# Target attention on one core: keys come in one load a round, two spread tiles, weights placed inside TensorE's turn

**Profile.** One profiled execution on the slowest core, in us unless ns is written; L12 is line 12 of the kernel. 1 busy time (PEld: TensorE's weight loads), 2 busy tenths in 40 slices (PEclk: granted clock), 3 DMA queues, 4 the chain that ended last, 5 costly groups with the idle time before them and its releaser, 6 DMA issues.

```text
span 505.8 us, 15504 instructions
## 1 busy us (share of the span) xinstructions
PE 238.9 (47%) x6751; PEld 212.1 (42%) x6751; DVE 393.8 (78%) x129; ACT 79.8 (16%) x295; POOL 308.4 (61%) x99
## 2 busy tenths in 40 slices
PE   2026354545735465145534355534355434455377
PEld 1015343544634465144533245433354433445366
DVE  1997898777887777998959778796878959779743
ACT  1031030302103021030212111021210212102021
POOL 1616777555776555957395573947739387483920
PEclk9999597666566666576766967678585675757597
DMA  8999999999999999999999999999999999999995
GB/s 347 416 431 426 429 434 430 428 421 429 431 441 423 423 427 423 415 408 434 435 436 422 422 429 431 439 427 426 421 432 432 434 426 419 433 427 440 417 425 219
DMA packets 17429, 212.52 MB, mean 420 GB/s; under 512 B 4080, under 2 KB 4240, under 8 KB 5264
## 3 DMA queue, kind: packets, MB, share of 16 engines
q1 hardware_dynamic: 14912, 211.77, 98.5%
q10 hardware_dynamic: 2512, 0.69, 0.6%
HBM read 211.93 MB, written 0.52 MB: 420 GB/s over the span
## 4 chain that ended last, share of the span: by engine, by line
DMA 48%; DVE 22%; issue 12%; PE 10%; POOL 4%; SPq 2%; ACT 1%; POOLq 0%; DVEq 0%
DMA key<-in_r_item_keys 24%; DMA value<-in_r_item_values 24%; DVE dots L279 15%; PE cross L495 7%; DVE key L274 7%; POOL key L210 4%; PE placed_ps L480 1%; PE mixed_ps L504 1%; SPq L147 1%; PE query L449 1%; SPq L136 0%; SPq L154 0%; ACT weights L361 0%; SPq L197 0%; ACT crossed L368 0%
## 5 line engine op out<-in xcount | busy, mean ns | idle before, releaser
L495 PE MATMUL cross<-value,spread 128*32 128x64 f32 x6400 | 164.3, 285 | 176.3 <-issue 74.5
L279 DVE TENSOR_REDUCE dots<-key 128x100 f32<-128x6400 f32 x32 | 218.2, 6820 | 18.1 <-POOL key L210 17.3
L495 PEld LDWEIGHTS cross<-value,spread 128*32 128x32 f32 x6400 | 152.7, 154 | 185.3 <-issue 164.6
L220 POOL TENSOR_TENSOR spread<-weights,own 128x1600 f32<-128x1600 f32 x60 | 171.7, 2884 | 74.2 <-ACT weights L361 74.2
L274 DVE TENSOR_TENSOR key<-key,query 128x4480 f32<-128x4480 f32 x32 | 154.3, 4821 | 75.7 <-DMA key<-in_r_item_keys 66.2
L210 POOL TENSOR_TENSOR key<-key,query_sb 128x1920 f32<-128x1920 f32 x32 | 136.4, 4263 | 100.0 <-DMA key<-in_r_item_keys 89.8
L368 ACT COPY crossed<-cross 128x64 f32<-128x64 f32 x64 | 13.1, 213 | 225.7 <-PE cross L495 225.5
L350 ACT ACTIVATE exps_sb<-scores,shift 32x200 f32<-32x200 f32 x64 | 29.4, 459 | 70.8 <-DVE recip L268 62.8
L480 PE MATMUL placed_ps<-exps_sb,place 128*128 128x200 f32 x128 | 32.6, 409 | 12.8 <-ACT exps_sb L350 9.3
L480 PEld LDWEIGHTS placed_ps<-exps_sb,place 128*128 128x128 f32 x128 | 26.9, 233 | 14.3 <-ACT exps_sb L350 9.5
L449 PE MATMUL query<-w_query,target_r 64*128 64x64 f32 x36 | 12.0, 434 | 40.8 <-DVE key L274 40.1
(11 more groups left out here) (32 smaller groups left out, 38.8 us busy)
## 6 DMA issues: line engine op xcount, KB each, us to landing
value<-in_r_item_values SPq DMA_DIRECT2D x63, 1600.0 KB, 21.8
key<-in_r_item_keys SPq DMA_DIRECT2D x31, 3200.0 KB, 17.1
key<-in_r_item_keys SPq DMA_DIRECT2D x4, 800.0 KB, 7.1
mask_raw<-in_r_mask SPq DMA_DIRECT2D x1, 1600.0 KB, 20.0
value<-in_r_item_values SPq DMA_DIRECT2D x1, 768.0 KB, 11.7
out<-out_sb ACTq DMA_DIRECT2D x16, 32.0 KB, 8.5
value<-in_r_item_values SPq DMA_DIRECT2D x1, 512.0 KB, 12.3
target_sb<-in_r_target_key SPq DMA_DIRECT2D x1, 384.0 KB, 19.9
```

The source lines that it names most:

```text
L220: nc.gpsimd.tensor_tensor(spread[:, t, :, :], weights[:, t, :].unsqueeze(2).to_broadcast([P, LI, TB]), own[:, :].unsqueeze(1).to_broadcast ...
L279: nc.vector.tensor_reduce(out=dots[:, c * CI:(c + 1) * CI], in_=key_sb[c][:, :, :], axis=AX.X, op=ALU.add).then_inc(summed, 1)
L495: last = nc.tensor.matmul(cross[t % 2][q:q + TB, 0:D], spread[:, t, i, :], value_sb[t][:, i * D:(i + 1) * D], start=(i < COLS), stop=(i >= ...
```

**Starting point.**

| what | before |
|---|---|
| time, median of 3 runs | 507.64 us |
| time of the profiled execution | 507.89 us |
| span of the profile | 505.8 us |
| moved by DMA | 212.52 MB, mean 420 GB/s |
| VectorE busy | 393.8 us (78%): sums 218.2 (32 x 6820 ns), products 154.3 (32 x 4821 ns) |
| GpSimd busy | 308.4 us (61%): spreads 171.7 (60 x 2884 ns), products 136.4 (32 x 4263 ns) |
| TensorE busy | 238.9 us (47%) |
| chain that ended last | DMA 48%, VectorE 22%, issue 12%, TensorE 10%, GpSimd 4% |

**Reference program.**

```python
q = target_key @ W_target.T
k = jnp.einsum('bld,ed->ble', item_keys, W_item)
v = jnp.einsum('bld,ed->ble', item_values, W_value)
scores = jnp.einsum('bd,bld->bl', q, k) / scaler
scores = scores + -100000000.0 * (1.0 - mask.astype(scores.dtype))
w = jax.nn.softmax(scores, axis=1)
return jnp.einsum('bl,bld->bd', w, v)
```

**Modification.** Each of two key tiles now holds a whole round of 200 items, and most rounds come in one load of 51200 B a partition; rounds 0, 14 and 15 still come in two chunks. A load of keys for round r + 2 waits for both sums of round r. The order of the loads becomes keys, then value tiles 2 and 3 of one round, then tiles 0 and 1 of the next. To make room, there are two spread tiles in place of four, and small start-up tensors lie in the last value tile. TensorE places the next round's weights after value tile 1 of the round, not ahead of the round; ScalarE's order follows. GpSimd multiplies both halves of a round's keys and then spreads the four weight tiles of the round before.

```diff
-    KEY_PIECES = [(0, 25), (25, 50), (50, 75), (75, 100)]
+    KEY_BUFS = 2
+    SPREAD_BUFS = 2
...
-        key_sb = [sb(f"key{c}", [P, CI, D]) for c in range(CHUNKS)]
+        key_sb = [sb(f"key{b}", [P, L, D]) for b in range(KEY_BUFS)]
...
-        spread = sb("spread", [P, RT, LI, TB])
+        spread = sb("spread", [P, SPREAD_BUFS, LI, TB])
...
+            def load_keys(r, b, free=True):
+
+                if free:
+                    sp.wait_ge(summed, CHUNKS * (r - 1))
+                sp.dma_start(key_sb[b][:, :, :].rearrange("p i d -> p (i d)"), keys_v[r]).then_inc(keys_in[b], 16)
+
+            def load_key_chunks(r, b, free=True):
+                for c in range(CHUNKS):
+                    if free:
+                        sp.wait_ge(summed, CHUNKS * (r - 2) + c + 1)
+                    sp.dma_start(key_sb[b][:, c * CI:(c + 1) * CI, :].rearrange("p i d -> p (i d)"),
+                                 keys_v[r, :, c * CI * D:(c + 1) * CI * D]).then_inc(
+                                     (keys_in if c else first_keys_in)[b], 16)
...
+            def between(r, first=False):
+
+                load_values(r, 2, first)
+                load_values(r, 3, first)
+                load_values(r + 1, 0, False)
+                load_values(r + 1, 1, False)
...
+            load_key_chunks(0, 0, free=False)
...
+            load_keys(1, 1, free=False)
             load_values(0, 0, True)
-            load_keys(1, 0, False)
             load_values(0, 1, True)
...
+            load_keys(2, 0)
+
+            sp.wait_ge(own_ready, 1)
+            sp.wait_ge(fold_ready, 1)
+            sp.wait_ge(folded, 1)
+            sp.wait_ge(turned_wv, 1)
+            sp.wait_ge(turned_target, len(TURNS))
+            between(0, first=True)
+            with sp.Fori(1, ROUNDS // 2 - 2) as h:
+                load_keys(2 * h + 1, 1)
+                between(2 * h - 1)
+                load_keys(2 * h + 2, 0)
+                between(2 * h)
             last = ROUNDS - 1
...
+            load_keys(last - 2, 1)
+            between(last - 4)
+
+            load_key_chunks(last - 1, 0)
+            between(last - 3)
+            load_key_chunks(last, 1)
+            between(last - 2)
+            load_values(last - 1, 2, False)
+            load_values(last - 1, 3, False)
             for t in range(RT - 1):
                 load_values(last, t, False)
...
+            def spread_weights(r, first=False):
 
                 pool.wait_ge(weights_ready, r + 2)
...
+                    if not (first and t < SPREAD_BUFS):
+                        pool.wait_ge(cross_ready, RT * r + t - 1)
...
+            with pool.Fori(1, ROUNDS // 2 - 1) as h:
+                whole(2 * h, 0, h + 1)
+                spread_weights(2 * h - 1)
+                whole(2 * h + 1, 1, h + 1)
+                spread_weights(2 * h)
...
+            place_weights(0)
             with pe.Fori(0, ROUNDS) as r:
-                place_weights(r)
+                cross_products(r, 0)
                 project_last(r)
-                cross_products(r, 0)
+
+                pe.wait_ge(multiplied, CHUNKS * (r + 2))
+                make_query(r + 2)
                 cross_products(r, 1)
                 pick(r, 0)
-
-                pe.wait_ge(multiplied, CHUNKS * (r + 2))
-                make_query(r + 2)
+                place_weights(r + 1)
                 cross_products(r, 2)
                 pick(r, 1)
```

More of the change, by code:

```diff
@@ L34, in target_attention @@
     HEAD = 4
-    SHIFT = 5
+    DIRECT = 2
     WR = 4
@@ L40, in target_attention @@
     MASKED = 100000000.0
-    assert COLS * TB == P and RT * TB == P and RT * LI <= 512 and ROUNDS * P == B
-    keys_v = keys.rearrange("(q r) (c i) d -> r c q (i d)", r=ROUNDS, c=CHUNKS)
+    assert KEY_BUFS == SPREAD_BUFS == 2 and COLS * TB == P and RT * TB == P and RT * LI <= 512 and ROUNDS * P == B
+    keys_v = keys.rearrange("(q r) i d -> r q (i d)", r=ROUNDS)
     values_v = values.rearrange("(q r) (o i) d -> r q o (i d)", r=ROUNDS, o=PARTS)
@@ L77, in target_attention @@
         out_sb = sb("out_sb", [P, D])
-        target_sb = sb("target_sb", [P, ROUNDS, D])
         target_r = sb("target_r", [D, P])
[L80 to L83, removed]
+        target_t = sb("target_t", [D, (ROUNDS - DIRECT) * P])
         w_query = sb("w_query", [D, D])
         wv_t = sb("wv_t", [D, D])
-        ident = sb("ident", [P, P])
         own = sb("own", [P, TB])
@@ L90, in target_attention @@
         place = sb("place", [P, PARTS, P])
+        n0 = ROUNDS * D
+        n1 = n0 + WR * D
+        n2 = n1 + WR * D
+        n3 = n2 + D
+        target_sb = value_sb[RT - 1][:, 0:n0].rearrange("p (r d) -> p r d", d=D)
+        wt_sb = value_sb[RT - 1][0:D // WR, n0:n1].rearrange("p (x d) -> p x d", d=D)
+        wi_sb = value_sb[RT - 1][0:D // WR, n1:n2].rearrange("p (x d) -> p x d", d=D)
+        wv_sb = value_sb[RT - 1][0:D, n2:n3]
+        ident = value_sb[RT - 1][:, n3:n3 + P]
         query, placed_ps = ps("query"), ps("placed_ps")
@@ L97, in target_attention @@
         mask_ps = turn[1]
-        keys_in = [sem(f"keys_in{c}") for c in range(CHUNKS)]
+        keys_in = [sem(f"keys_in{b}") for b in range(KEY_BUFS)]
+        first_keys_in = [sem(f"first_keys_in{b}") for b in range(KEY_BUFS)]
         values_in = [sem(f"values_in{t}") for t in range(RT)]
-        key_pieces_in = sem("key_pieces_in")
         rest_in = [sem(f"rest_in{n}") for n in range(1, len(VALUE_PIECES))]
@@ L157, in _ @@
+            load_key_chunks(0, 0, free=False)
             sp.dma_start(mask_raw[:, :, :], mask_v).then_inc(mask_in, 16)
-            sp.dma_start(wv_sb[:, :], w_value).then_inc(wv_in, 16)
+            sp.dma_start(wv_sb, w_value).then_inc(wv_in, 16)
             sp.dma_start(target_sb[:, HEAD:, :], target_v[:, HEAD:, :]).then_inc(target_rest_in, 16)
+            load_keys(1, 1, free=False)
             load_values(0, 0, True)
-            load_keys(1, 0, False)
             load_values(0, 1, True)
-            load_values(0, 2, True)
@@ L164, in _ @@
[L164 to L187, removed]
-            last = ROUNDS - 1
-            load_keys(last, 1, False)
@@ L190, in _ @@
-            for t in range(RT):
-                load_values(last - 1, t, False)
+            load_keys(2, 0)
[10 more added lines that the diff above has]
+                between(2 * h)
@@ L201, in _ @@
         def _(pool):
-            nc.gpsimd.memset(ident[:, :], 0.0).then_inc(ident_zero, 1)
+            nc.gpsimd.memset(ident, 0.0).then_inc(ident_zero, 1)
             pool.wait_ge(ident_zero, 1)
-            nc.gpsimd.affine_select(out=ident[:, :], in_=ident[:, :], compare_op=ALU.not_equal, fill=1.0,
+            nc.gpsimd.affine_select(out=ident, in_=ident, compare_op=ALU.not_equal, fill=1.0,
                                     base=0, pattern=[[-1, P]], channel_multiplier=1).then_inc(ident_ready, 1)
@@ L206, in _, with multiply @@
             nc.gpsimd.memset(exps_sb[:, :, :, :], 0.0).then_inc(exps_clear, 1)
-            def multiply(r, c):
+            def multiply(r, b, c):
                 pool.wait_ge(query_copied, r + 1)
[L210 to L215, removed]
-                pool.wait_ge(weights_ready, r + 2)
[L218 to L222, removed]
@@ L224, in body @@
-            def body(r, first, ahead):
-                pool.wait_ge(keys_in[0], 16 * (r + 1))
-                multiply(r + 1, 0)
-                for t in range(RT):
[L229 to L237, removed]
@@ L238, in _, with whole @@
-            pool.wait_ge(own_ready, 1)
[L239 to L242, removed]
+                items = key_sb[b][:, c * CI:c * CI + PI, :]
+                nc.gpsimd.tensor_tensor(items, items, query_sb[:, :].unsqueeze(1).to_broadcast([P, PI, D]),
+                                        ALU.mult).then_inc(first_multiplied, 1)
+            def whole(r, b, nth):
+                pool.wait_ge(keys_in[b], 16 * nth)
+                for c in range(CHUNKS):
+                    multiply(r, b, c)
@@ new lines, in chunks @@
+            def chunks(r, b, nth, parted):
+                pool.wait_ge(first_keys_in[b], 16 * parted)
+                multiply(r, b, 0)
+                pool.wait_ge(keys_in[b], 16 * nth)
+                multiply(r, b, 1)
+            def spread_weights(r, first=False):
+                pool.wait_ge(weights_ready, r + 2)
+                for t in range(RT):
+                    if not (first and t < SPREAD_BUFS):
+                        pool.wait_ge(cross_ready, RT * r + t - 1)
+                    nc.gpsimd.tensor_tensor(
+                        spread[:, t % SPREAD_BUFS, :, :], weights[:, t, :].unsqueeze(2).to_broadcast([P, LI, TB]),
+                        own[:, :].unsqueeze(1).to_broadcast([P, LI, TB]), ALU.mult).then_inc(spread_ready[t], 1)
@@ new lines, in _ @@
+            chunks(0, 0, 1, 1)
+            pool.wait_ge(own_ready, 1)
+            whole(1, 1, 1)
+            spread_weights(0, first=True)
+            with pool.Fori(1, ROUNDS // 2 - 1) as h:
```

(98 more changed lines are left out.)

**Estimate beforehand.** The prediction took the loads to bound the kernel: 507.6 - 4.8 (fewer packets) - 1 (fuller queue) = about 502 us, taken as 502.8 because the fixed cost rested on one round; range 499 to 508 us.

**Effect.** New time over old: 0.9960, so close to no change.

The changed kernel takes 505.72 us (median of 6 runs, 505.64 to 506.31); the kernel before, run beside it, takes 507.58. The ratio is 0.9960, with a 95% interval of 0.9947 to 0.9973. The profiled execution's span falls from 505.8 to 503.9 us.

A forecast was written before the change was run, and what follows sets the result against it.

The forecast's parts named there:

- the loads bound the kernel: Whole kernel: DMA engines at nine tenths or more in all slices but first and last, about 428 GB/s; compute engines beneath.
- halving the packets saves 0.37 us a round: Key loads: a fixed cost per packet makes a round of keys 14.6 us, not 14.98; 4.8 us over 13 whole rounds.
- a fuller queue is worth 1 us: Load queue: whole double buffering should fill slices that fall to 408 to 423 GB/s; counted as 1 us.
- later spreading and placing stay off the path: Spreads and TensorE's weight placing, moved later: off the path, with no term in the sum.
- The rival named in the prediction: Kernel's end: large packets save nothing; last four value tiles wait for spread and product, adding 5 us; slower had chance 0.10.

**Why the prediction missed.**

The forecast was 502.8 us, 4.8 us less than before; the change gave 1.9 us.

**The main cause of the outcome.** The kernel is bound by its loads, and the change makes the stream of loads shorter: its last byte lands at 499.32 us, 2.14 us earlier. About half of the gain in time is packets: with only the whole loads split in two again the time went from 505.72 to 506.64 us and the round from 30.56 to 30.64 us. The other 0.94 us (507.58 - 506.64) go with the order of loads and the start. In that same split kernel the stream ends 1.01 us earlier than before the change. The trace places 0.52 us of it in the one round in which the old kernel's load order shifts by a key chunk and its queue all but ran to its end; this was read from the traces, not isolated by a run. Another 0.39 us lie in the start-up loads, which land at 23.97 us, not 24.36; with only the first chunk's pieces dropped from the old kernel they land at 23.96 us too, though its time then rises to 512.07 us, as its first query then comes 5.2 us later. In the changed kernel itself they land at 24.16 us, so of this part 0.2 us differ between executions.

**That the loads bound the kernel: right.** The DMA engines are busy for nine tenths or more of every slice of the span but the first and last, as before, and VectorE (392.7 us), GpSimd (308.6) and TensorE (223.5) stay below the span of 503.9 us.

**That halving the packets saves 0.37 us a round: the step that failed.** The mechanism is there, its size is not: 0.073 us a round, so 13 rounds give 1.0 us and not 4.8. Cutting the keys into eight loads, for a lever seven times as long, cost 0.54 us a round, 9.6 ns a packet where the prediction had used 0.37 us / 8 = 46.

The fault lay in the reading: the starts of engines were taken as the landings of loads. The products of a value tile start some time after its landing, and not always the same time. The tile whose products start at 264.05 us had landed at 263.81, 0.24 us before; the tile ahead of it had landed at 260.00, 0.12 us before its start; the key chunk behind it landed at 271.43, 0.11 us before VectorE's. So some 0.12 us had been added to one gap and taken from the next, and the sum over a round still matched its period and hid the error. By the landings the value tile took 3.81 us and the key chunk 7.62, twice as much, so of the 0.37 us nothing is left. Other value tiles there took 3.82 to 3.92; two ordinary ones (3.84) less one chunk are 0.06 us, the size that the runs confirm. A small difference of two large gaps, from one round, carried 4.8 of the 5.8 us in the sum.

Two rows of the kernel before, from its timeline, show ScalarE's copy of the tile ahead and the weight load of the product at 264.05 us:

```profile
263.23 0.21 ACT L368 COPY crossed<-cross 128x64 f32<-128x64 f32 x1 [8.31 <-PE cross L495]
264.04 2.75 PEld L495 LDWEIGHTS cross<-value,spread 128*32 128x32 f32 x100 [1.17 <-ACT crossed L368]
```

The profile names the copy as the end of the weight load's wait, and the product's own row names the load. The copy ended at 263.44 us, ahead of the landing, so it did not hold the product back. The trace's records of TensorE's sequencer fill the 0.24 us: the wait for the tile ends at 263.89 us, an operation that prepares the next wait at 263.99, and then the weight load starts. Ahead of the products at 260.12 us one such operation stands, to 260.07. So even a start with the right label lies behind the landing by what the sequencer still has to do.

**That a fuller queue is worth 1 us: near in size to the 0.94 us that packets do not explain, but by luck.** The dips in the bytes moved per slice were taken as an empty queue. The changed kernel's slices dip deeper (to 387 GB/s), while its rounds land evenly every 30.56 us. Only the one round in which the old load order shifts was real, 0.52 us.

**That later spreading and placing stay off the path: nearly right.** The stream ends 2.14 us earlier, but the span only 1.88. In the changed kernel the placing for a round that doesn't exist sits between the last value tiles; timeline of its end:

```profile
494.02 2.74 PE L530 MATMUL placed_ps<-exps_sb,place 128*128 128x200 f32 x8
496.69 1.65 PE L545 MATMUL cross<-value,spread 128*32 128x64 f32 x100
...
498.50 1.65 PE L545 MATMUL cross<-value,spread 128*32 128x64 f32 x100
```

The last tile's products run through without waiting for the last load (499.32 us), so TensorE, and not the load, ended the kernel. That the placing is to blame is argued: the changed kernel without it, its last turn written out, brought code fetches of its own and took 510.18 us.

**The rival named in the prediction, 512 us because the last four tiles wait for two spread tiles: didn't happen.** The last spread, on VectorE, ran from 493.77 to 495.59 us, and its products began at 498.50.

**What to carry to other kernels.**

Read what a load costs from the period of the same event over several rounds, or from recorded landings, never from one difference of engine starts; and before multiplying such a difference by the number of rounds, see whether the packets that it charges could cost that much when their number is raised. Where the loads are already back to back, a larger packet returns only its fixed cost (9.2 to 9.6 ns here), and double buffering mainly buys freedom from delays elsewhere: here it hid a start that was 5 us later. Price a change at the start together with the buffer that lets the next load go ahead.

**What the runs showed of the hardware.**

- A packet cost 9.2 to 9.6 ns beyond its bytes, from loads of 51200, 25600 and 6400 B a partition (periods 30.56, 30.64 and 31.10 us for a round of keys and values), if the price is put on packets and not on loads, of which each had 8 packets an engine.
- Large packets on one queue delay small loads on another: 128 KB of targets took 8.3 us behind 6400 B packets and 13.5 us behind 25600 B ones.
- Writing out the last turn of a loop of TensorE took 4.5 us more (510.18 against 505.72), with two halts of 1.6 and 1.7 us beside 16384 B instruction loads. "Runtime: NRT & Kernel Launch" of the Trainium skill (section on instruction fetch mechanics) calls the crossing of such a block mostly hidden; in this run it was not, and the measurement decides.
